# Weight lookup by full chunks in a ring of ten blocks, with lookup and rounds in one block

### What does this kernel compute?

```python
def _L1_ffn_ref(x, lut, gate_idx, up_idx, down_idx):      # HIDDEN 512, INTER 1376, 16 table entries
    gate = _ghost_linear(x, gate_idx, lut)                # w = lut[idx]; einsum('bsh,oh->bso', x, w)
    up = _ghost_linear(x, up_idx, lut)
    h = jax.nn.silu(gate) * up
    return _ghost_linear(h, down_idx, lut)
...
    x = x + _L0_ffn_ref(_L0_cond_ref(x, fside, fside, L0_cond_w, L0_cond_u, cond), router_weight, router_bias, expert_bias)
    x = x + _L1_ffn_ref(_L1_cond_ref(x, fside, fside, L1_cond_w, L1_cond_u, cond), lut, gate_idx, up_idx, down_idx)
# in _bi_wkv (the scan, forward, and again reversed in time):
    a = a * decay + ekv_t
    b = b * decay + ek_t
```

### Which lines change?

The indices come as bytes (a chunk is 128 x 1536 bytes) where before they were 32-bit words. A mask is one AND on pairs of bytes, with a pattern for the bit, where before two shift-and-AND steps over a half made all four. Nine chunks are looked up whole and the last two in halves. Leaves lie in a ring of ten blocks of 128 x 1536: a chunk's eight leaves come in two groups of four, and four selects (two for the pairs, one, one) fold them. The block boundary between lookup and rounds is gone with its clearing of semaphores: chunks 9 and 10 of batch 0 are finished in the first parts of the rounds (two steps more there, `ZEROTH_AT`), the split of batch 1's input (`XHI_AT`, `XLO_AT`) and the sum and store of batch 0 are parts of the rounds too, and `k` for the first two units is loaded while the last chunks are looked up.

```diff
+        packed = sb("packed", [P, 7 * WJ], U8)
+        idx_sb, bit0 = ([packed[:, n * WJ:(n + 1) * WJ] for n in at] for at in ((2, 0), (3, 1)))
+        bits = [packed[:, n * WJ:(n + 1) * WJ] for n in (4, 5, 6)]
...
-            v["leaves1"] = sb("leaves1", [P, 2, 4, HB], F32, tmp)
+            v["ring"] = sb("ring", [P, 10, WJ], F32, tmp)
...
-        block_lookup(nc, v)
-
-        block_rounds(nc, v)
+        block_rest(nc, v)
...
-def take_bits12(V, v, dve, h):
-    V.tensor_scalar(v["bits12"][h % 2], v["idx_sb"][h % 3].bitcast(I16), 6, 0x180, ALU.logical_shift_left,
-                    ALU.bitwise_and).then_inc(v["bits12_ready"], 1)
-def take_bits03(V, v, dve, h):
-    V.tensor_scalar(idx16, idx16, 5, 0x100 + BIT0, ALU.logical_shift_left,
-                    ALU.bitwise_and).then_inc(v["bits03_ready"], 1)
+def take_bit(V, v, dve, j, b):
+    dve.wait_ge(v["idx_in"][j % 2], 16 * (j // 2 + 1))
+    dst = v["bit0"][j % 2] if b == 0 else v["bits"][b - 1]
+    V.tensor_scalar(dst.bitcast(I16), v["idx_sb"][j % 2].bitcast(I16), 0x101 << b, None,
+                    ALU.bitwise_and).then_inc(v["masks_ready"], 1)
...
-    FIRST_AT = (1, 3, 5, 8, 10, 12, 15, 17, 19, 21, 24)
-    SECOND_AT = (27, 29, 31, 34, 36, 38, 40, 42, 45, 47, 49)
+    ZEROTH_AT = (0, 3)
+    FIRST_AT = (4, 6, 8, 10, 12, 14, 16, 18, 20, 22, 24)
+    SECOND_AT = (27, 28, 31, 34, 36, 38, 40, 42, 45, 47, 49)
-    XHI_AT = ((25, 25, 25, 25), (49, 49, 49, 49))
-    XLO_AT = ((25, 26, 25, 26), (49, 50, 49, 50))
+    XHI_AT = ((2, 2, 2, 2), (25, 25, 25, 25), (49, 49, 49, 49))
+    XLO_AT = ((3, 3, 3, 4), (25, 26, 25, 26), (49, 50, 49, 50))
+    SUM_AT = (5, 26, 50)
...
+            def leaves(p, g):                          # ScalarE
+                j, cols = columns_of(p)
+                act.wait_ge(masks_ready, 4 * j + 1)
+                both = pair_blocks(p, g)
+                for odd in (1, 0):
+                    for m in (1, 0):
+                        n = 2 * ORDER[2 * g + m] + odd
+                        if p >= 1 and (p >= 2 or odd or g == 1):
+                            act.wait_ge(*freed(p, g, odd, m))
+                        ins = nc.scalar.activation(both[odd][:, m, :], bit0[j % 2][:, cols], ACT.Identity,
+                                                   bias=lut_in[:, 2 * n:2 * n + 1], scale=lut_d[:, n:n + 1])
+                ins.then_inc(leaves_ready, 1)
...
+            for p in range(NP):
+                if p + 1 < NP:
+                    leaves(p + 1, 0)
+                if 1 <= p <= J0:
+                    silu_early(p - 1)
+                if p + 1 < NP:
+                    leaves(p + 1, 1)
+                else:
+                    silu_of(J0)
+                high(p)
+                if 1 <= p <= J0 - 1:
+                    high_early(p - 1)
...
+            for p in range(NP):                        # VectorE
+                select(p, 0)
+                if p >= 1:
+                    low(p - 1)
+                if 2 <= p <= J0 or p == J0 + 2:
+                    low_early(p - 2 if p <= J0 else J0 - 1)
+                select(p, 1)
+                V.copy_predicated(first, mask[:, None, :].to_broadcast([P, 2, mask.shape[1]]),
+                                  second).then_inc(fours_done, 1)
+                if ahead and p == last_piece(j):
+                    take_bit(V, v, dve, j + 1, 1)
+                V.copy_predicated(first[:, 0, :], bits[2][:, cols], first[:, 1, :]).then_inc(weight_full, 1)
+                if ahead and p == last_piece(j):
+                    take_bit(V, v, dve, j + 1, 2)
+                    take_bit(V, v, dve, j + 1, 3)
+                    if j + 2 < FJ:
+                        take_bit(V, v, dve, j + 2, 0)
+                if 1 <= p <= J0 - 1 or p == J0 + 1:
+                    hidden_early(p - 1 if p < J0 else J0 - 1)
```

More of the change, by code:

```diff
@@ L53, in build @@
         act_h = [sb(f"act_h{p}", [P, T]) for p in range(2)]
+        with ExitStack() as early:
+            x1s = [*act_h, *(sb(f"x1s{p}", [P, T], F32, early) for p in range(2))]
         hh = [sb(f"hh{p}", [P, T], F32R) for p in range(2)]
@@ L96, in build @@
         held = {n: sem(f"held_{n}") for n in ("act", "dve", "pool", "pe", "sp")}
-        idx_in = [sem(f"idx_in{p}") for p in range(3)]
-        bits12_ready = sem("bits12_ready")
-        bits03_ready = sem("bits03_ready")
+        idx_in = [sem(f"idx_in{p}") for p in range(2)]
+        masks_ready = sem("masks_ready")
         leaves_ready = sem("leaves_ready")
@@ L359, in _ @@
                 load(x, xb, x_first, 1, c)
-            for h in range(2):
-                load_idx(v, sp, h)
+            for j in range(2):
+                load_idx(v, sp, j)
             for n in range(R2 * CC):
@@ L715, in _ @@
             constants_lut(nc, v, dve)
[L716 to L719, removed]
+            for b in range(4):
+                take_bit(V, v, dve, 0, b)
+            take_bit(V, v, dve, 1, 0)
             for c1 in range(CC + 1):
@@ L916, in block_rounds, with load_idx @@
-def block_rounds(nc, v):
-    sb, S, begin_round = v["sb"], v["S"], v["begin_round"]
-    (x, k, x1_dram, rw, rb, ident, u_in, osc, base1, xh, xl, wh, wl, hh, hl, kb) = (
-        v[n] for n in "x k x1_dram rw rb ident u_in osc base1 xh xl wh wl hh hl kb".split())
+def load_idx(v, sp, j):
+    sp.dma_start(v["idx_sb"][j % 2], v["idx"][j]).then_inc(v["idx_in"][j % 2], 16)
+def take_bit(V, v, dve, j, b):
[3 more added lines that the diff above has]
+                    ALU.bitwise_and).then_inc(v["masks_ready"], 1)
@@ new lines, in block_rest @@
+def block_rest(nc, v):
+    sb, S, begin_round = v["sb"], v["S"], v["begin_round"]
+    ring, bit0, bits, lut_in, lut_d, x1_first = (v[n] for n in "ring bit0 bits lut_in lut_d x1_first".split())
+    leaves_ready, pairs_done, fours_done, weight_full, weight_hi, weight_lo, masks_ready = (
+        v[n] for n in "leaves_ready pairs_done fours_done weight_full weight_hi weight_lo masks_ready".split())
+    (x, k, x1_dram, rw, rb, ident, u_in, osc, base1, xh, xl, wh, wl, hh, hl) = (
+        v[n] for n in "x k x1_dram rw rb ident u_in osc base1 xh xl wh wl hh hl".split())
@@ L933, in block_rounds @@
+    NP = FULL + 4
+    halves = ring[:, 4:10, :].rearrange("p b (two n) -> p (b two) n", two=2)
+    ORDER = (0, 2, 1, 3)
+    J0 = FULL
+    ZEROTH_AT = (0, 3)
+    FIRST_AT = (4, 6, 8, 10, 12, 14, 16, 18, 20, 22, 24)
+    SECOND_AT = (27, 28, 31, 34, 36, 38, 40, 42, 45, 47, 49)
+    TAKEN_AT = {part: J0 + n for n, part in enumerate(ZEROTH_AT + FIRST_AT + SECOND_AT)}
     PARTS = 3 * (U + 1)
@@ L940, in block_rounds @@
     GATE_AT = ((25, 25, 25, 25), (49, 49, 49, 49))
-    XHI_AT = ((25, 25, 25, 25), (49, 49, 49, 49))
-    XLO_AT = ((25, 26, 25, 26), (49, 50, 49, 50))
+    XHI_AT = ((2, 2, 2, 2), (25, 25, 25, 25), (49, 49, 49, 49))
+    XLO_AT = ((3, 3, 3, 4), (25, 26, 25, 26), (49, 50, 49, 50))
+    SUM_AT = (5, 26, 50)
     ADD_AT = ((21, 21, 21, 21), (45, 45, 45, 45))
     MIXED_AT = ((21, 21, 22, 22), (45, 45, 46, 46))
-    LOGITS_AT, PICKED_AT, SPREAD_AT = (20, 50), (24, 56), (26, 58)
-    MIX_AT = ((27, 28, 29, 30), (60, 61, 62, 62))
+    LOGITS_AT, PICKED_AT, SPREAD_AT = (53, 83), (57, 89), (59, 91)
+    MIX_AT = ((60, 61, 62, 63), (93, 94, 95, 95))
     def due(table, at):
-        for r in range(RB):
+        for r in range(len(table)):
             if isinstance(table[r], int):
@@ L955, in due, with columns_of, last_piece, pair_blocks @@
                 yield from ((r, c) for c in range(CC) if table[r][c] == at)
+    def columns_of(p):
+        j, half = (p, None) if p < FULL else (FULL + (p - FULL) // 2, (p - FULL) % 2)
+        return j, slice(0, WJ) if half is None else slice(half * HB, (half + 1) * HB)
+    def last_piece(j):
+        return j if j < FULL else FULL + 2 * (j - FULL) + 1
+    def pair_blocks(p, g):
+        of = ring if p < FULL else halves
+        first = 2 * (p % 2) if p < FULL else (10, 2, 0, 2)[p - FULL]
+        e, o = (first, 8) if g == 0 else (4, 6)
+        return of[:, e:e + 2, :], of[:, o:o + 2, :]
+    def freed(p, g, odd, m):
+        if p == FULL:
+            return pairs_done, 2 * FULL - (g == 0)
+        if p in (FULL + 1, FULL + 2) and g == 0 and not odd:
+            return fours_done, FULL
+        if odd:
+            return pairs_done, 2 * (p - 1) + g + 1
+        if g == 1:
+            return fours_done, p
+        return (weight_full if m else weight_lo), p - 1
     def unit(u):
@@ L970, in t @@
             return sb(f"{name}_rounds", shape, dt, tmp)
-        bits = v["bits_pair"][:, :].bitcast(F32)
-        pairs = v["idx_pair"][:, :].bitcast(F32)
+        spare = v["packed"][:, :].bitcast(F32)
+        ekv1, *den, rec0, rec1 = (spare[:, n * T:(n + 1) * T] for n in range(5))
+        rec = [rec0, rec1]
+        kb1, ek1, ekv0 = (t(n, [P, T])[:, :] for n in ("kb1", "ek1", "ekv0"))
         s = [t(f"s{p}", [P, 2, T]) for p in range(2)]
-        ek = [pairs[:, p * T:(p + 1) * T] for p in range(2)]
-        km = pairs[:, 2 * T:3 * T]
```

(149 more changed lines are left out.)

215 lines of the change are left out of this document (34 added, 181 removed).

### What does the profiler show before the change?

How to read it: one execution, slowest core, us unless ns; L and a number is a source line. 1 busy time by engine, 2 the same in 40 slices (tenths; PEclk the granted TensorE clock), 3 DMA queues, 4 the chain that set the end, 5 groups by cost and what they waited for, 6 DMA issues and landing times. The chain is left out here.

```text
span 733.1 us, 6246 instructions
## 1 busy us (share of the span) xinstructions
PE 556.6 (76%) x1994; PEld 389.8 (53%) x1994; DVE 556.2 (76%) x658; ACT 422.6 (58%) x558; POOL 258.3 (35%) x190
## 2 busy tenths in 40 slices
PE   4889888705665566664579997784989997799998
PEld 1343334303544444443357686552778865578886
DVE  6999999849999999987547989648787896431112
ACT  6245254389999999967336875336468644411110
POOL 3985765600000000000055976255488554200000
PEclk9999999956788888887689999787899999999999
DMA  8000000012211111110130110012401012130001
GB/s 287 2 1 1 29 29 1 37 42 63 74 43 43 44 43 43 44 43 0 56 117 15 30 44 29 14 44 93 152 29 44 15 30 71 59 114 1 1 0 59
DMA packets 17969, 34.54 MB, mean 47 GB/s; under 512 B 2640, under 2 KB 2768, under 8 KB 17936
## 3 DMA queue, kind: packets, MB, share of 16 engines
q1 hardware_dynamic: 17936, 34.14, 14.3%
HBM read 25.74 MB, written 8.39 MB: 47 GB/s over the span
## 5 line engine op out<-in xcount | busy, mean ns | idle before, releaser
L1379 DVE TENSOR_TENSOR ps_u<-act_h,ps_u 128x512 f32<-128x512 f32 x33 | 22.8, 692 | 82.4 <-PE ps_u L1288 75.7
L270 POOL TENSOR_TENSOR xl<-base,xh 128x512 fp32r<-128x512 f32 x3 | 4.2, 1434 | 221.6 <-ACT xh L264 221.6
L1087 ACT ACT_TABLE_LOAD x54 | 69.3, 1283 | 8.1 <-PEq L760 7.1
L1127 ACT ACTIVATE hh<-ps_u 128x512 fp32r<-128x512 f32 x33 | 19.7, 597 | 93.4 <-DVE ps_u L1379 93.4
L1288 PE MATMUL ps_g<-xh,wh 128*128 128x512 f32 x108 | 46.7, 432 | 24.1 <-DVE xl L1472 15.5
L175 PE MATMUL ps_u<-xh,wh 128*128 128x512 f32 x36 | 23.4, 650 | 48.0 <-DVE wl L882 48.0
L891 DVE COPY_PREDICATED even_leaves<-bits_pair,odd_leaves 128x3072 f32<-128x3072 uint8 x13 | 46.5, 3578 | 12.3 <-ACT even_leaves L812 12.3
L1133 ACT ACTIVATE act_h<-ps_g 128x512 f32<-128x512 f32 x33 | 19.7, 598 | 59.1 <-PE ps_g L1288 58.9
L1288 PE MATMUL ps_g<-xh,wl 128*128 128x512 f32 x108 | 46.0, 425 | 0.0
L1288 PE MATMUL ps_g<-xl,wh 128*128 128x512 f32 x108 | 45.6, 422 | 0.0
L1288 PE MATMUL ps_u<-xh,wh 128*128 128x512 f32 x108 | 44.4, 411 | 0.8 <-DVE hl L1385 0.7
(11 more groups left out here) (292 smaller groups left out, 1766.4 us busy)
## 6 DMA issues: line engine op xcount, KB each, us to landing
idx_pair<-in_idx SPq DMA_DIRECT2D x15, 384.0 KB, 3.0
kb<-in_k SPq DMA_DIRECT2D x16, 256.0 KB, 2.7
idx_sb<-in_idx SPq DMA_DIRECT2D x7, 384.0 KB, 3.1
kb_first<-in_k SPq DMA_DIRECT2D x8, 256.0 KB, 4.6
xb_first<-in_x SPq DMA_DIRECT2D x8, 256.0 KB, 4.8
base_rounds<-in_x SPq DMA_DIRECT2D x8, 256.0 KB, 4.8
xs_rounds<-in_x SPq DMA_DIRECT2D x8, 256.0 KB, 2.9
x_scratch<-base_rounds SPq DMA_DIRECT2D x8, 256.0 KB, 2.0
```

Of the source, the lines that this page charges most:

```text
L270: of.tensor_tensor(self.v["xl"][:, c, :], self.v["base1"][:, c, :], self.v["xh"][:, c, :].bitcast(F32), ALU.subtract).then_inc(self.S["x_l ...
L1087: nc.scalar.preload_act_table_set(name)
L1127: nc.scalar.activation(hh[j % 2][:, :], ps_u[:, :], ACT.Copy).then_inc(S["h_hi"], 1)
L1379: V.tensor_tensor(ps_u[:, :], act_h, ps_u[:, :], ALU.mult).then_inc(S["h_full"], 1)
```

### How long did it take before?

| what | value |
|---|---|
| median time | 734.77 us |
| the profiled execution's own time | 734.86 us |
| its span in the profile | 733.1 us |
| TensorE busy | 556.6 us (76%) |
| VectorE busy | 556.2 us (76%) |
| ScalarE busy | 422.6 us (58%) |
| GpSimd busy | 258.3 us (35%) |
| granted TensorE clock, mean | 0.887 |

### Faster or slower?

The kernel now needs 4.1% less time.

The changed kernel takes 704.21 us (median of four, 702.43 to 705.37) against 735.03 us for the kernel before in the same runs (734.12 to 736.57). The ratio is 0.9589, with a 95% interval of 0.9568 to 0.961: 30.8 us less. The profiled execution took 705.37 us with a span of 703.6 us, against 734.86 and 733.1 us.

The account below looks back on a forecast made before the run. The prediction took VectorE and ScalarE as both full in the steady lookup, so only work taken off both shortens it. The rounds start 33 us earlier (8, 10 and 15) and 12 return: 734.8 - 33 + 12 = 714 us, range 703 to 726.

Parts of the forecast that it names:

- its two parts: Lookup: 8 us saved over nine full chunks and 10 us over the last four halves.
- The seam: Between the last select's followers and the rounds' first scan: without the barrier, 3 us in place of 18, 15 less.
- The steady lookup: Nine full chunks: VectorE and ScalarE both full; 16.6 us a chunk in place of 17.5, 8 us less.
- the forecast's 0.12 us: ScalarE in the lookup: 0.12 us saved on each of eight leaves, about 0.9 us in all for a full chunk.
- The last halves: Lookup's last four halves: with the ring they overlap, about 9.5 us each in place of 12.1, 10 us less.
- the 12 of 17 us given back: Rounds: two chunks of turn 0 run inside, TensorE has little room for them, so 12 of 17 us return.
- the tighter schedule: Rounds: with two chunks and x split, TensorE-bound at lower clock, 2.5 us longer per unit, 742 us; slower 0.06.

### Why the forecast of 714 us held, and what it left out

The forecast was 714 us, from four terms; the measured time is 704.21, inside its range of 703 to 726 but near its end. The move was 30.8 us where 21 were forecast. That the time lies inside the range is partly luck: a cause of 7 to 9 us was not in the sum at all, and another term fitted for a wrong reason.

**The main cause** is the lookup. In the traces it ends 16.8 us earlier (the last low part starts at 343.9 us instead of 360.7), where 18 were forecast for its two parts. With the last four halves put back into one set of leaf blocks the kernel took 11.2 us more, and with each leaf of a full chunk written by two instructions 7.2 us more. VectorE's share, the ANDs and the joined selects, was not taken back alone and is read from the traces. The second cause is one that the forecast did not have: the new step table. A unit of the rounds has three parts, and the table says at which parts VectorE and ScalarE take up TensorE's products of a chunk (one step for each). Put alone into the kernel before, the new table won 7.3 us (727.55 against 734.80); beside the changed lookup, with the seam put back, it won 9.2 (706.97 against 716.19). The seam, the stretch between the lookup's last weights and the first scan of the rounds, was forecast at 15 us less and 12 returned, 3 us in all. It is worth 2.8 us (706.97 with it put back under the new table, 704.21 without), hardly clear of noise. The single costs sum to 11.2 + 7.2 + 9.2 + 2.8 = 30.4 us; they are taken from runs that differ by one thing each, and such costs need not add up.

**The steady lookup, 8 us forecast.** The argument was that both VectorE and ScalarE are full, so that only work taken off both counts, and that a chunk would take 16.6 us in place of 17.5. It takes 16.6 in the middle, where the kernel before takes 17.7, and 16.3 on the mean; nine chunks end 9.6 us earlier. The reason held. VectorE sets the new pace: it is busy 61.90 of 62 us, and about 1.1 us of its work in a chunk is gone, where about 1 was forecast (the four ANDs take 1.06 us in place of 1.88 from start to start, the selects 12.67 in place of 12.95). ScalarE has to be relieved too: with its leaves written in two instructions it was busy 62.00 of 62 us, and the period in the middle rose to 17.1 us. The leaf of 1536 elements takes 1657 ns on the mean where two of 768 take 2 x 1013, so the saving is 0.37 us by these durations, though from start to start it is about 0.28 (four long ones follow in 6.24 us, four short ones in 3.69), and the forecast's 0.12 us was less than half of either. That did not move the time much, as ScalarE was no longer the engine that sets the pace. By the Trainium skill, "ScalarE: Activation LUTs", section "What ACT_TABLE_LOAD costs", an activation takes 186 ns and 0.833 ns an element, and about 93 ns more for each pointer operand; with two of them an estimate from these figures is 1.01 us for 768 elements and 1.65 us for 1536, and the trace agrees (1.013 and 1.657).

**The last halves, 10 us forecast.** Measured 7.2 us in the trace, 11.2 us when taken back alone. The term was about right.

**The seam, 15 us forecast, and the 12 of 17 us given back for the two chunks that move into the rounds.** As places on the clock both held: the first scan came another 17.2 us earlier, and from unit 0 to unit 2 the changed kernel takes 12.8 us longer than the same kernel with the seam put back (33.0 against 20.2). The forecast set VectorE's 20.55 busy of 30 us in 330 to 360 beside the seam, but that stretch is the lookup's last halves; in the seam itself, 360.7 to 379.9, VectorE is busy 7.42 of 19.20 us. And the reason given for the 12 us, that the rounds leave TensorE little room, was wrong. With 60 of the chunks' 72 matmuls left out the time fell by 3.1 us only, and units 0 to 2 still took 30.5 us. Of the 12.8 us, 5.2 are work of VectorE that has moved into this stretch (busy 22.89 against 17.73 us), and 7.6 are more waiting. The traces show the waits as a chain in the order of the engines' programs: ScalarE splits chunk 9 behind exponentials for the first units, TensorE stands 9.47 us for it, VectorE makes its low parts of the new batch's input only behind unit 1's first scan, the new batch's first products wait for these, and VectorE's next scan waits 5.90 us for the product. With the matmuls left out, ScalarE split the input 4.2 us sooner after unit 0's start, but the new batch's first product came only 0.3 us sooner: VectorE's order holds it, and not the two chunks' products. No run moved these places. A start that comes early before such a chain gives back what it wins: 15.4 us of earlier start (361.3 to 345.9) less 12.8.

**The step that failed** is the sum's silence on the step table. The forecast read the tables only as two more steps and "the tighter schedule", a danger. In the kernel before, VectorE's program holds a step's product at a fixed place between its scans, and where TensorE is not done, the scan behind it waits as well. The profile of the kernel before had shown two such places, between units 6 and 7:

```profile
465.97 0.70 DVE L1379 TENSOR_TENSOR ps_u<-act_h,ps_u 128x512 f32<-128x512 f32 x1 [3.53 <-PE ps_u L1288]
...
480.90 0.70 DVE L1379 TENSOR_TENSOR ps_u<-act_h,ps_u 128x512 f32<-128x512 f32 x1 [4.12 <-PE ps_u L1288]
```

In the kernel with the changed lookup, the seam put back and the old table, these two waits are 7.3 us. Moving just two numbers, so that the two steps are taken one part later, took them away, shortened the stretch from unit 6 to unit 7 from 24.8 to 17.3 us, and the kernel by 3.8 us. The other changes of the table show less. At the start, where the first step now comes at part 4 and not at part 1, unit 2 starts 20.2 us after unit 0 in place of 26.1, but 4.4 of these 5.9 us are gone again at unit 6. From unit 9 to unit 10, where the second table has 28 for 29, the stretch is 2.0 us shorter (11.15 against 13.15). Neither was tried alone.

### What carries over to other kernels?

When an engine's program interleaves two streams, a table of places is a change in its own right: read for each place whether the engine waited there, and forecast it as a term, separate from the work that is added or removed. An earlier start is worth only what the first chain behind it lets through, so follow that chain through the engines' programs before a gap is counted as a gain; that TensorE was busy 24.6 of the 33.0 us from unit 0 to unit 2 did not tell that its work was what the stretch waited for. And where two engines are both full, take the saving of each by its own spacing back to back, as the smaller saving sets the pace.

### What did the runs show of the hardware?

- The layout of the index bytes made no difference to the leaves: 768 bytes that lie four apart took 1013 to 1018 ns on the mean, 768 adjacent bytes 1016 ns. The predicated copies under byte masks took 3578 and 3729 ns on the mean with masks four bytes apart (two groups), and 3620 and 3726 ns with adjacent ones (128 x 3072 values).
- A mask operation of 768 int16 elements took more than half of the time of one of 1536: medians of 348 and 560 ns by duration, 0.27 and 0.48 us from start to start. The shorter one is an AND alone, the longer one a shift and an AND.
- Leaving out 60 matmuls did not raise TensorE's granted clock: in 345 to 380 us it was 0.77, with them 0.80; from unit 0 to unit 2 it was 0.70 and 0.81.
